# dt of the next tile made on GpSimd instead of VectorE, with a positive part on ScalarE and two scatters in other places

## The diff under test

GpSimd gets a function `step` that adds `zpre` and `zexp` into `dt`, and calls it ahead of the product dx = dt * y, behind the product with C for the pair of groups that holds the place `dx`. ScalarE takes the positive part of `zpre` in place ahead of the logarithm, in all tiles. VectorE no longer calls its own `step` in the slots; it still makes dt of the first tile ahead of them. In the slots of layer 1 the four scatters stand behind the products of groups 0, 2, 6 and 12 instead of 0, 2, 4 and 6 (the last slot has places of its own, which stay).

```diff
-                      scatters=(7, 9, 11, 13) if layer == 0 else (0, 2, 4, 6), **project(0))
+                      scatters=(7, 9, 11, 13) if layer == 0 else (0, 2, 6, 12), **project(0))
...
+            def step(x):
+                pool.wait_ge(zlog_done, x + 1)
+                if not early(x, 1):
+                    pool.wait_ge(steps_kept, 16 * x)
+                nc.gpsimd.tensor_tensor(dt[:], zpre[:], zexp[:], ALU.add).then_inc(dt_done, 1)
+
...
                     if project and at["dx"] in (i, i + 1):
+                        step(project[0])
                         step_times_y(project[0], project[1])
...
             def z_log(x):
                 act.wait_ge(zexp_done, x + 1)
+                nc.scalar.activation(zpre[:], zpre[:], ACT.Relu)
                 nc.scalar.activation(zexp[:], zexp[:], ACT.Ln, bias=one).then_inc(zlog_done, 1)
...
-                    if project:
-                        x, l, _ = project
-                        if i == at["dt"]:
-                            step(x)
```

## The computation

```python
h = tok(x)                                   # patches @ W + position
y = layernorm(h)
for i in range(2):                           # the scan layers
    dt = softplus(y @ Wdt[i] + bdt[i])       # max(z, 0) + log(1 + exp(-|z|))
    B, C = y @ WB[i] + bB[i], y @ WC[i] + bC[i]
    a = exp(dt[..., None] * A[i])            # 128 channels x 16 states
    b = (dt * y)[..., None] * B
    s = linear_scan(a, b)                    # s[t] = a[t] * s[t-1] + b[t]
    y = relu(sum(s * C, over states) + D_skip[i] * y) @ Wlin[i] + blin[i]
h = h + y @ Wdec + bdec
h = h + moe(layernorm(h))                    # softmax, top 2 of 8, relu(x W1 + b1) W2 + b2
```

## Where the time went without the edit

| what | value |
| --- | --- |
| median of 3 runs | 743.51 us |
| the profiled execution's own time | 742.85 us |
| its span in the profile | 741.0 us |
| VectorE (DVE) busy | 610.1 us, 82% |
| TensorE (PE) busy | 533.5 us, 72% |
| GpSimd (POOL) busy | 497.9 us, 67% |
| ScalarE (ACT) busy | 402.8 us, 54% |
| mean granted TensorE clock | 0.844 |

### Its profile

The page is one execution under the profiler, slowest core; times in us unless marked ns, Lnnn a source line. Parts: engine busy times, 40 slices in busy tenths (PEclk is TensorE's granted clock), DMA queues, the critical chain, the costliest instruction groups (busy, mean ns, idle before and its releaser), DMA issues. The chain is left out here.

```text
span 741.0 us, 12082 instructions
## 1 busy us (share of the span) xinstructions
PE 533.5 (72%) x2590; PEld 285.3 (38%) x2590; DVE 610.1 (82%) x1215; ACT 402.8 (54%) x818; POOL 497.9 (67%) x424
## 2 busy tenths in 40 slices
PE   3575854986878678788686686658569886999920
PEld 0121221223233223323232322213258876999920
DVE  2188999899999999999999999599837664676748
ACT  1553753766566566676476555445256554666610
POOL 0037667566599789778869957686855666677753
PEclk9965986899698997797799778768779999999965
DMA  9676674964866757658478496357022222222235
GB/s 245 208 190 146 169 187 104 234 163 123 207 145 181 189 135 217 144 142 215 125 194 195 117 234 155 81 135 182 20 49 59 69 67 65 68 60 59 63 138 208
DMA packets 70624, 105.38 MB, mean 142 GB/s; under 512 B 13849, under 2 KB 64926, under 8 KB 70336
## 3 DMA queue, kind: packets, MB, share of 16 engines
q1 hardware_dynamic: 60672, 91.53, 48.5%
q0 software_dynamic: 7616, 9.31, 4.5%
q10 hardware_dynamic: 2304, 4.20, 1.5%
HBM read 81.28 MB, written 15.98 MB: 131 GB/s over the span
## 5 line engine op out<-in xcount | busy, mean ns | idle before, releaser
L455 POOL TENSOR_TENSOR hc_all<-state_all,C 128x996 f32<-128x996 f32 x128 | 272.1, 2127 | 149.5 <-DVE state_all L959 106.3
L959 DVE TENSOR_TENSOR_SCAN state_all<-decay,psum 128x498 f32<-128x498 f32 x256 | 300.6, 1177 | 2.1 <-ACT decay L664 1.5
L664 ACT ACTIVATE decay<-spreadt,acol 128x496 f32<-128x496 f32 x256 | 178.5, 705 | 128.9 <-DMA spreadt<-steps 85.9
L1307 PE MATMUL psum<-S_dx,spreadr 128*128 128x498 f32 x256 | 164.1, 657 | 97.7 <-DMA S_dx<-dx_lo 53.2
L938 DVE TENSOR_TENSOR psum<-psum,B 128x498 f32<-128x498 f32 x256 | 168.5, 663 | 23.0 <-PE psum L1307 22.5
L1307 PEld LDWEIGHTS psum<-S_dx,spreadr 128*128 128x128 f32 x256 | 55.6, 222 | 237.4 <-DVE state_all L959 127.9
L434 POOL DMA_INDIRECT queue<-staged,seats x64 | 83.7, 1307 | 24.3 <-issue 15.6
L482 POOL DMA_INDIRECT results<-hT,goes_now x70 | 70.2, 1003 | 43.8 <-issue 23.6
L1223 PE MATMUL psum<-hc_all,gath 128*32 128x498 f32 x512 | 87.7, 768 | 14.6 <-POOL hc_all L455 14.5
L1386 PE MATMUL psum<-hc_all 128*128 128x128 f32 x560 | 76.9, 281 | 13.6 <-DVE hc_all L1067 13.2
L1377 PE MATMUL psum<-hT,hc_all 128*128 128x128 f32 x560 | 78.5, 285 | 0.9 <-ACT hT L732 0.9
(11 more groups left out here) (171 smaller groups left out, 645.8 us busy)
## 6 DMA issues: line engine op xcount, KB each, us to landing
spreadt<-steps SPq DMA_DIRECT2D x256, 249.0 KB, 5.5
xg<-queue SPq DMA_DIRECT2D x70, 64.5 KB, 1.9
steps<-dt SPq DMA_DIRECT2D x16, 249.0 KB, 2.7
S_dx<-dx_hi SPq DMA_DIRECT2D x32, 124.5 KB, 2.3
S_dx<-dx_lo SPq DMA_DIRECT2D x32, 124.5 KB, 2.3
moe_all<-w_down SPq DMA_DIRECT2D x1, 2560.0 KB, 15.8
moe_all<-w_up SPq DMA_DIRECT2D x1, 2064.0 KB, 8.7
moe_all<-results SPq DMA_DIRECT2D x8, 256.0 KB, 6.6
```

What stands on the lines that cost most here:

```text
L455: nc.gpsimd.tensor_tensor(hc_all[:, (i % 8) * TOK:(i % 8 + 2) * TOK].rearrange("p (g n) -> p g n", g=2), state_all[:, i % 4:i % 4 + 2, :], ...
L664: nc.scalar.activation(decay[i % 4][:, :, 1:LENGTH], spreadt[i % AHEAD][:, :, 1:LENGTH], ACT.Exp, scale=acol[:, layer, group(i):group(i) + ...
L959: nc.vector.tensor_tensor_scan(state[i % 4], decay[i % 4][:].rearrange("p b t -> p (b t)"), bank(DX + i % 4), 0.0, ALU.mult, ALU.add).then ...
L1307: nc.tensor.matmul(bank(DX + i % 4), spreadr[:, g % 8, :], S_dx[par][:, g // 8, :], start=True, stop=True).then_inc(rep_dx, 1)
```

## On the chip

Run time went up by 5.4%.

The changed kernel took 785.19 us, the median of 4 runs (784.02 to 785.93); the kernel before took 745.0 us in the same comparison (4 runs). The ratio is 1.0535, with a 95% interval from 1.0492 to 1.0578: slower by 40 us. The profiled execution of the changed kernel has a span of 783.6 us.

A forecast was written before the change was run, and what follows sets the result against it. VectorE was taken to bound the kernel while the 16 slots run. 5 x 5.1 = 25.5 us lost and 10 x 1.0 us won give +15 us: 743.5 + 15 = 758.5 us, predicted 758, between 749 and 766.

The forecast's parts named there:

- the late scatter would hold ScalarE, then scan 15, in five slots: Layer 1 slots: ScalarE's refill of `staged` waits for the last scatter, now behind groups 12 and 13, delaying scan 15.
- 5.1 us a slot with the gain of dt inside: Five layer 1 slots: each ends about 5 us later, 5 x 5.1 = 25.5 us lost in sum.
- it lands as before 2.5 us later: Last scatter of a layer 1 slot: ends at 370.0 and lands at 372.5, with the landing time seen before.
- the prediction's own steps: One layer 1 slot: scatter ends 370.0, lands 372.5, exponential of group 15 at 373.9, scan 15 at 374.6.
- scan 15 was put near 369.5 before: Same layer 1 slot, kernel before: scan 15 stood near 369.5, one pitch behind scan 14.
- the 1 us of dt would be won in each of the ten other slots: VectorE, slots without the stall: dt's 1.01 us leaves each tile and comes off the end, 10 x 1.0 us won.
- GpSimd's new operation was put at nothing: GpSimd behind groups 4 and 5: gets a product-sized operation for dt, with no loss entered in the sum.
- dt comes about 4 us later without a stall from the transfers of the steps: Steps for groups 13 to 15: dt some 4 us later, but wanted only several scans later, so no stall.
- The other side named in the prediction: Layer 1 slots: stall under 2 us each, dt's 15 us win, about 737 us; chance of faster 0.05.

## Afterwards

### Why the prediction had the right side and too small a size

The kernel went from 745.0 to 785.19 us, ratio 1.0535 (1.0492 to 1.0578). The main cause is the place of the last scatter in the slots of layer 1, behind groups 12 and 13 instead of 6 and 7. ScalarE may refill `staged` for the next tile, behind its exponential of group 14, only when that scatter has landed; ScalarE works in order, so the decay of group 15 waits with it, and scan 15 on VectorE too. This happens in five slots; from scan 14 to scan 15 it took 10.1 us there instead of 1.4. With the moved scatters alone, dt left on VectorE, the kernel took 787.5 us against 744.3; with everything of the change but the moved scatters it took 742.8. With the last scatter one pair of groups earlier than in the change, and all else of it, one run took 761.4 us.

Point by point:

- That the late scatter would hold ScalarE, then scan 15, in five slots, and that the kernel would be slower: right. The five slots together grew by 40.0 us.
- The size of it, 5.1 us a slot with the gain of dt inside: too small; it was 8.0 us. The step that failed is "it lands as before 2.5 us later", the time from the end of the scatter until it has landed. From the end of the scatter on GpSimd to the refill it took 4.1 to 5.1 us (mean 4.7) against 2.1 to 2.5 us (mean 2.4) before. At its new place the scatter meets the broadcasts of the next slot's steps: in one of the slots seven were issued ahead of its end, the DMA share was 1.05 in the first half of its landing and 0.75 over the whole, and it had been 0.24 at the old place. With those broadcasts cut to 32 of 498 columns the landing took 2.3 us again, and scan 15 came 7.8 us behind scan 14, which is what the prediction's own steps give (366.8 to 374.6). This term was mis-sized by 5 x 2.3 = 12 us. A smaller slip is that scan 15 was put near 369.5 before; the trace has it at 369.19, 0.3 us a slot more to lose. The Trainium skill, Trainium Kernel Development and Optimization, section Key Constraints, says that transfers issued from SyncE, ScalarE and GpSimd all run on the same 16 DMA engines and interleave. This case agrees: a scatter issued from GpSimd landed 2.3 us later among broadcasts issued from SyncE.
- That the 1 us of dt would be won in each of the ten other slots, 10 us in all: wrong. The eleven slots without the stall came to 323.1 us against 322.5. The step that failed is that GpSimd's new operation was put at nothing, as if GpSimd kept up. VectorE is freed of 1.01 us a slot and GpSimd is loaded with 1.25 us where it had no pause; its products free the state buffers later and the scans wait for them. With the scatters in their old places those waits were 8.0 us between 60 and 450 us, against 0.2 us before, while VectorE's busy time fell by 8.6 us in that stretch (381.5 to 372.9): what was won was handed back. With GpSimd's dt cut to 16 columns as well the waits fell to 0.9 us and the kernel took 735.3 us against 746.3, so 11 of the 15 us are there once GpSimd has room; dt also came 1.0 us earlier in that run, which it does not separate. In the first five slots, where GpSimd has no scatters, the changed kernel did win time (150.0 to 146.2 us). In the changed kernel itself GpSimd explains only about half of what was given back: of 8.7 us less work of VectorE in the eleven slots, 4.7 us went into waits for GpSimd's products and 4.5 us into longer waits for TensorE's replications. Why those grew stays open.
- The two misses, 12 and 10 us, make up 22 of the 27 us between the forecast of 758 and the measured 785; of the rest about 3 us lie in the five slots and 2 us outside the slots.
- That dt comes about 4 us later without a stall from the transfers of the steps: it came 4.4 us later in a layer 0 slot, and outside the five gaps the scans waited 2.2 us for exponentials against 1.5 us before; 1.3 us of that was a single wait, behind a transfer of the steps. So there was next to no such stall. It was not tested by itself.
- The other side named in the prediction, that the landing comes early enough or the last slots absorb so much, that the stall costs under 2 us a slot: the opposite came true. From scan 14 to scan 15 it cost 8.7 us more a slot, and the stretch behind the last scan took 216.0 us against 213.8, so nothing was absorbed at the end.

The Trainium skill, GPSIMD Engine Reference, section 3.1 Elementwise — side-by-side cycle accounting, gives an addition of two float32 inputs of 2,048 elements as 1.96 times slower there than on VectorE. Here dt took 1.25 us on GpSimd as an addition and 1.01 us on VectorE as a maximum and an addition in one instruction, 1.24 times; for these two forms the measurement decides.

### What to carry to other kernels

Before a transfer is moved to a later place, look for who waits for it to land, not only at the engine that issues it: an engine that works in order passes such a wait to everything behind it. Take its landing time from a stretch where the DMA engines are as full as at the new place. And work that leaves the bottleneck engine is won only if the engine that takes it has room between the two operations where it is put; the average share of busy time (67% here) does not tell that, as GpSimd worked for over 20 us without a pause of more than 0.2 us around the place of dt.

### What the runs showed of the hardware

- The same scatter, 1.34 us on GpSimd each time, landed 2.1 to 2.5 us behind its end at its old place, where the DMA share over the landing was 0.13 to 0.54. At its new place it landed in 4.1 to 5.1 us (share 0.68 to 1.01), and in 2.2 to 2.5 us with the broadcasts cut to 32 columns (share 0.12 to 0.27).
- The share does not order the landings. One pair of groups earlier the scatter landed in 3.3 to 3.9 us at a share of 0.91 to 1.06; there two to four broadcasts of 249 KB had been issued before its end and not yet landed. In four slots of the changed kernel there were five, and it landed in 4.6 to 5.1 us at a share of 0.68 to 0.75.
- Broadcasts cut to half of their partitions gave a DMA share of 0.53 ahead of the scatter's end and 0.45 in the 2 us behind it, and a mean landing of 4.0 us: half of the bytes took away only 0.7 of the 2.3 us of contention.
- While TensorE stood idle in the gap its granted clock was 0.50, the level of 1.2 GHz; over the span it was 0.816 against 0.844 before. VectorE's waits for TensorE's replications rose from 22.5 to 27.4 us over the whole execution, and to 26.7 us with dt on GpSimd and the scatters in their old places, where the clock was 0.840. That leaves little for the clock; it was not tested by itself.
